# First norm's transposed fp16 copy made by DMA instead of TensorE

**Trace summary.** One profiled execution on the slowest core, in us unless ns is written; L12 is line 12 of the kernel. 1 busy time (PEld: TensorE's weight loads), 2 busy tenths in 40 slices (PEclk: granted clock), 3 DMA queues, 4 the chain that ended last, 5 costly groups with the idle time before them and its releaser, 6 DMA issues.

```text
span 1199.2 us, 16633 instructions; the slowest of 8 cores (1195.3 to 1199.2 us)
## 1 busy us (share of the span) xinstructions
PE 1163.9 (97%) x5876; PEld 547.5 (46%) x5876; DVE 639.4 (53%) x939; ACT 247.0 (21%) x403; POOL 94.7 (8%) x173
## 2 busy tenths in 40 slices
PE   4999999899989999999999999999999999999997
PEld 1444445565444444444444444444444444444443
DVE  0153335655776855565575553455454657743545
ACT  0100101333444422222222222222221000000001
POOL 4010000000000000000000000000023101011000
PEclk8999999999999999999999999999999999999998
DMA  9999999875869955756584664456479915496634
GB/s 132 161 207 258 300 196 249 268 203 127 163 189 250 172 93 87 124 97 99 86 135 78 102 105 75 71 99 103 80 105 140 132 28 81 93 193 153 147 125 176
DMA packets 42992, 170.38 MB, mean 142 GB/s; under 512 B 4512, under 2 KB 5536, under 8 KB 30624
## 3 DMA queue, kind: packets, MB, share of 16 engines
q0 software_dynamic: 27920, 100.67, 52.3%
q1 hardware_dynamic: 14576, 67.30, 16.6%
q10 hardware_dynamic: 416, 1.34, 0.3%
HBM read 253.19 MB, written 16.78 MB: 225 GB/s over the span
## 4 chain that ended last, share of the span: by engine, by line
PE 95%; DMA 2%; DVE 1%; issue 1%; ACT 0%; POOL 0%; DVEq 0%; ACTq 0%; POOLq 0%
PE pb L638 41%; PE pb L728 13%; PE pb L719 11%; PE pb L321 6%; PE pb L317 5%; PE pb L559 3%; PE pb L337 2%; PE pb L413 2%; PE pb L481 2%; PE pb L530 2%; PE pb L349 2%; DMA xch<-xT 2%; PE pb L392 1%; PE pb L377 1%; PE pb L418 1%
## 5 line engine op out<-in xcount | busy, mean ns | idle before, releaser
L638 PE MATMUL pb<-x1T,gq 128*128 128x512 f16 x864 | 192.7, 379 | 0.0
L638 PE MATMUL pb<-tsum,ssum 128*128 128x512 f16 x704 | 159.1, 379 | 0.0
L728 PE MATMUL pb<-dT,h 128*128 128x512 bf16 (+2 forms) x732 | 152.2, 371 | 0.0
L638 PEld LDWEIGHTS pb<-x1T,gq 128*128 128x128 bf16 x864 | 84.5, 98 | 102.0
L728 PEld LDWEIGHTS pb<-dT,h 128*128 128x128 bf16 x732 | 71.2, 98 | 81.1
L638 PEld LDWEIGHTS pb<-tsum,ssum 128*128 128x128 bf16 x704 | 68.9, 98 | 83.1
L966 DVE TENSOR_TENSOR partg<-pb,partg 128x512 f32<-128x512 f32 x60 | 41.4, 691 | 109.3 <-PE pb L638 107.7
L1505 ACT ACTIVATE partg<-partg,gsc 128x512 f32<-128x512 f32 x66 | 47.6, 721 | 166.5 <-DVE partg L966 166.5
L638 PE MATMUL pb<-tsum,gq 128*128 128x512 f16 x352 | 79.6, 379 | 0.0
L638 PE MATMUL pb<-x1T,ssum 128*128 128x512 f16 x352 | 79.6, 379 | 0.0
L321 PE MATMUL pb<-wv,xch 128*128 128x512 bf16 x320 | 70.4, 379 | 0.0
(11 more groups left out here) (164 smaller groups left out, 1288.3 us busy)
## 6 DMA issues: line engine op xcount, KB each, us to landing
gq<-gud POOLq DMA_DIRECT2D x44, 1024.0 KB, 13.0
stg<-wqd SPq DMA_DIRECT2D x16, 1024.0 KB, 22.3
stg<-prd SPq DMA_DIRECT2D x16, 1024.0 KB, 11.3
xch<-xT POOLq DMA_DIRECT2D x30, 512.0 KB, 20.8
w<-dnd POOLq DMA_DIRECT2D x44, 256.0 KB, 8.4
dT<-dnd POOLq DMA_DIRECT2D x22, 512.0 KB, 7.5
y<-xq SPq DMA_DIRECT2D x8, 1024.0 KB, 8.7
x1fd<-y SPq DMA_DIRECT2D x8, 1024.0 KB, 7.1
```

What stands on the lines that cost most here:

```text
L638: mm = pe.matmul(bank[b][:], lhs[:, k * 128:(k + 1) * 128], rhs(k), start=(start and k == 0), stop=(k == 7), skip_group_check=not start)
L728: return pe.matmul(bank[b][:, 0:hi - lo], row[inner(pos), tt // 4][:, (tt % 4) * 128:(tt % 4 + 1) * 128], dT[s % 8][:, pos % 4, lo:hi], st ...
```

**Starting point.**

| | before |
|---|---|
| time, median of 3 | 1200.77 us (1200.14 to 1201.04) |
| profiled execution | 1200.77 us; span of its slowest core 1199.2 us |
| PE busy | 1163.9 us, 97% |
| DVE, ACT, POOL busy | 639.4, 247.0, 94.7 us |
| one eviction of a turned half, ScalarE / VectorE | 1.02 us / 0.69 us, x8 each |
| x load (y<-xq), fp32 row store (x1fd<-y), 1024 KB each | 8.7 us / 7.1 us from issue to landing |
| gate/up weights (gu<-gud, gq<-gud), 1024 KB | 15.9 us / 13.0 us to landing |

**Task.**

```python
x = _layernorm(x + attn(x, WQ, bQ, WK, bK, WV, bV, proj))   # causal, 16 heads summed in one score
x = _layernorm(x + ffn(x, gate_w, up_w, down_w, gate_s, up_s, down_s))

# attn
scores = einsum('btd,bsd->bts', Q, K); attn = softmax(causal(scores)) / sqrt(128); return (attn @ V) @ proj
# ffn, 5632 wide, ternary weights
hdn = silu((xf @ gate_w.T) * gate_s) * ((xf @ up_w.T) * up_s); return (hdn @ down_w.T) * down_s
```

**Change tried.** The fp16 copy is turned by `dma_start_transpose` on the sync queue, from SBUF to SBUF, one call for each tile, ahead of (tiles 7 to 4) or behind (tiles 3 to 0) the tile's fp32 store. TensorE's transposes, their two evictions for each tile and the fp16 identity go. Whoever waited for the evictions now waits for the semaphore `d_x1T`.

```diff
@@ -531,20 +526,6 @@
                                start=(d == 0), stop=(d == 3))
             mm.then_inc(full[b], 1)
 
-        def turn_x1(i):
-            nonlocal nt
-            if i == order[0]:
-                pe.wait_ge(idh_done, 1)
-            pe.wait_ge(x1b_done, place[i] + 1)
-            for h in range(2):
-                b = T_BANKS[nt % len(T_BANKS)]
-                nt += 1
-                pe.wait_ge(free[b], claim(("tx", i, h), b))
-                for d in range(8):
-                    mm = pe.transpose(bankh[b][:, d * 128:(d + 1) * 128],
-                                      x1b[:, (h * 8 + d) * 128:(h * 8 + d + 1) * 128], idh[:])
-                mm.then_inc(full[b], 1)
-
         def ahead(n, h):
             if h == 0:
                 pe.wait_ge(d_gu[n % 4], 16 * (n // 4 + 1))
...
@@ -552,9 +533,7 @@
                 b = 2 * (n % 2) + w
                 pe.wait_ge(free[b], claim(("gu"[w], n) if h else ("p", n, w), b))
                 if n == 0 and h == w == 0:
-                    for i in range(4):
-                        for x in range(2):
-                            pe.wait_ge(*free_of(("tx", i, x)))
+                    pe.wait_ge(d_x1T, 16 * 4)
                 for ct in range(8 * h, 8 * h + 8):
                     mm = pe.matmul(bank[b][:], gu[n % 4][:, w, ct, :], x1T[0][:, ct, :], start=(ct == 0),
                                    stop=(ct % 8 == 7), skip_group_check=(h == 1))
...
@@ -605,14 +584,10 @@
             for c in value_chunks(i)[:2]:
                 turn_p(i, c)
             project(lo, 3, S_BANKS[(ns + 1) % 3])
-            if prev is None:
-                values(i, 2)
-            else:
-                values(i, 2, {i - 2: lambda lo=lo: turn_x1(lo + 1)})
+            values(i, 2)
             prev = i
         project(7, 0, 0)
         project(7, 1, 1)
-        turn_x1(0)
         project(7, 2, 7)
         project(7, 3, 6)
         turn_z(4)
...
@@ -624,11 +599,9 @@
             ahead(n, 0)
             project(i, 2, 7)
             project(i, 3, 6)
-            turn_x1(i + 1)
             ahead(n, 1)
         ahead(4, 0)
         ahead(4, 1)
-        turn_x1(4)
         ahead(5, 0)
         ahead(5, 1)
...
@@ -914,12 +887,6 @@
             ve.tensor_scalar(out=y[:], in0=y[:], scalar1=mv[:, h, 0:1], scalar2=rstd[:, h:h + 1],
                              op0=OP.subtract, op1=OP.mult).then_inc(norm_done, 1)
 
-        def turn_x1(i):
-            b = at["tx", i, 1][0]
-            ve.wait_ge(*full_of(("tx", i, 1)))
-            ve.tensor_copy(x1T[i // 4][:, 8:16, (i % 4) * 128:(i % 4 + 1) * 128],
-                           bankh[b].rearrange("p (d t) -> p d t", d=8)).then_inc(free[b], 1)
-
         def sum_x1(lo, hi):
             nonlocal t_n
             cols = slice((lo - 4) * 128, (hi - 4) * 128)
...
@@ -928,10 +895,7 @@
                 return x1T[tch][:, 8 * kh:8 * kh + 8, cols].rearrange("p (g k) t -> p g k t", g=2)
 
             t1, t2, t4 = (tsum[:, g:g + 2, 0, :, cols] for g in (2, 0, 4))
-            for i in range(lo, hi):
-                for h in range(2):
-                    ve.wait_ge(*free_of(("tx", i, h)))
-                    ve.wait_ge(*free_of(("tx", i - 4, h)))
+            ve.wait_ge(d_x1T, 16 * (place[lo] + 1))
             ve.tensor_sub(t1, x1(1, 0), x1(0, 0)).then_inc(t_done, 1)
             t_n += 1
             ve.wait_ge(t_done, t_n)
...
@@ -1188,13 +1150,11 @@
                     ve.tensor_copy(pxT[:, 4 * kx:4 * kx + 4, :].rearrange("p d t -> p (d t)"),
                                    bank[b][:]).then_inc(free[b], 1)
             else:
-                turn_x1(lo + 1)
                 norm(lo)
             evac_z(i)
             prev = i
         project(7, 0)
         project(7, 1)
-        turn_x1(0)
         project(7, 2)
         project(7, 3)
         stats(7, (0, 1, 2, 3))
...
@@ -1372,15 +1330,8 @@
             if place[i] == 0:
                 se.wait_ge(ptread, z_read(NT - 1))
             else:
-                se.wait_ge(*full_of(("tx", order[place[i] - 1], 1)))
+                se.wait_ge(d_x1T, 16 * place[i])
             se.activation(out=x1b[:], in_=y1[buf1[place[i]]][:], func=AF.Copy).then_inc(x1b_done, 1)
-
-        def turn_x1(i):
-            b = at["tx", i, 0][0]
-            se.wait_ge(*full_of(("tx", i, 0)))
-            se.activation(out=x1T[i // 4][:, 0:8, (i % 4) * 128:(i % 4 + 1) * 128],
-                          in_=bankh[b].rearrange("p (d t) -> p d t", d=8),
-                          func=AF.Copy).then_inc(free[b], 1)
 
         def keep(n):
             for w in range(2):
...
@@ -1689,6 +1635,11 @@
                 sp.wait_ge(exp_done, exp_last(4))
             sp.dma_start(out=y1[b][:], in_=xq[i]).then_inc(d_xq[b], 16)
 
+        def turn_x1(i):
+            sp.wait_ge(x1b_done, place[i] + 1)
+            sp.dma_start_transpose(out=x1T[i // 4][:, :, (i % 4) * 128:(i % 4 + 1) * 128],
+                                   in_=x1b[:]).then_inc(d_x1T, 16)
+
         def store_x1(i):
             b = buf1[place[i]]
             sp.wait_ge(norm_done, place[i] + 1)
...
@@ -1720,16 +1671,21 @@
         load_xq(0)
         load_xq(1)
         store_x1(3)
+        turn_x1(3)
         load_xq(2)
         store_x1(2)
+        turn_x1(2)
         load_xq(3)
         store_x1(1)
+        turn_x1(1)
         load_xq(4)
         store_x1(0)
+        turn_x1(0)
         load_xq(5)
         load_xq(6)
         load_xq(7)
         for i in (7, 6, 5, 4):
+            turn_x1(i)
             store_x1(i)
         for ch in range(4):
             if ch == 0:
```

More of the change, by code:

```diff
@@ L157, in build_program @@
     idb = small("idb", [128], BF16, 2)
-    idh = sb("idh", [128], F16, 205.25)
     mx = small("mx", [2, 8])
@@ L174, in build_program @@
     bankb = [b[:].bitcast(BF16) for b in bank]
-    bankh = [b[:].bitcast(F16) for b in bank]
     def sem(name):
@@ L205, in build_program @@
         "tw_done", "sw_done", "group_done", "b1_done", "ca_done", "join_done", "mul_done"))
-    idh_done, t_done, s_done, sil_done, h_done, e_done = (sem(nm) for nm in (
-        "idh_done", "t_done", "s_done", "sil_done", "h_done", "e_done"))
+    d_x1T, t_done, s_done, sil_done, h_done, e_done = (sem(nm) for nm in (
+        "d_x1T", "t_done", "s_done", "sil_done", "h_done", "e_done"))
     c_done, k_done = sem("c_done"), sem("k_done")
@@ L462, in last_chunk, with values @@
             mm.then_inc(ptread, 1)
-        def values(i, ahead, hooks=None):
-            hooks = hooks or {}
+        def values(i, ahead):
             cs = value_chunks(i)
@@ L483, in values @@
                     mm.then_inc(ptread, 1)
-                if m in hooks:
-                    hooks[m]()
         def turn_z(i):
@@ L1137, in ve_program @@
         ve.tensor_sub(bkh[:, :, 1], bkc[:], bkh[:, :, 0]).then_inc(bkh_done, 1)
-        ve.wait_ge(d_c["idb"], 16)
-        ve.tensor_copy(idh[:], idb[:]).then_inc(idh_done, 1)
         evac_v(6, 0)
@@ L1460, in se_program @@
                     norm_a(3)
-                if prev is not None and m == i - 2:
-                    turn_x1(lo + 1)
                 if prev is not None and m == i:
```

**Predicted.** TensorE was taken to bound the kernel where the change acts: -10.5 us of TensorE work and waits, +6.7 for tile 0, +1.5 for slips and delayed weight loads, sum -2.3 us; predicted 1198.3 us, range 1190 to 1212.

**Outcome.** The kernel now needs 2.0% more time.

The changed kernel took 1227.18 us median (1217.70 to 1426.29 over 4 runs) against 1200.90 us before (4 runs): ratio 1.0195, 95% interval 1.0121 to 1.0269, so slower by about 2%. The profiled execution took 1227.93 us.

A forecast was written before the change was run, and what follows sets the result against it.

The forecast's parts named there:

- Landing of 8 to 12 us, likeliest 10: Each of the eight added 512 KB DMA transposes was estimated to land in 8 to 12 us, likeliest 10.
- Tiles 7 to 4 mostly hide in 10 us of slack, 1.5 us for what slips: Late transposes have about 10 us before anything needs them; slips and weight loads delayed by added traffic cost 1.5 us.
- TensorE bounds the stretch, so its transposes are time saved, 10.5 us of 11.6: From 370 us on TensorE is always busy; removing transposes and eviction waits gains 11.6 us gross, 10.5 trusted.
- 3.1 us of waits for the evictions are part of the gain: From 280 to 425 us, attention transposes waited 3.1 us for banks held by the removed evictions; counted as gain.
- Tile 0 lies on the path and costs 6.7 us: First matmul needing all four tiles comes a 10 us landing after the fp16 copy; 3.3 sufficed before, so 6.7 later.
- The stated way to the other side: Landings of 18 us or more under full DMA engines, tile 0 costing 15 us: 1215 us; slower by over 0.2%: 0.35.

**Why the prediction was wrong.**

The forecast was 1198.3 us, slightly faster, with a range up to 1212 us and a chance of 0.50 for faster. The kernel is 1.95% slower. The main cause: DMA transposes of tiles 7 to 4 run beside 1024 KB loads of gate and up weights and 1024 KB stores, and in that company one of them may take 18 to 38 us to land in place of 4.5 (called a crawl here); the slowest core then waits. With tiles 3 to 0 alone turned by DMA the kernel took 1205.09 us against 1202.05 (ratio 1.0031); with tiles 7 to 4 alone it took 1222.54 to 1237.20 us (ratio 1.0235).

- **Landing of 8 to 12 us, likeliest 10: wrong as a single figure.** It was estimated from two medians of plain transfers on the same queue. The measured time depends on what else is under way: 4.4 to 5.3 us for tiles 3 and 0, with no weight load beside, 16.5 to 24.5 us for tile 2, issued while the last of a burst of four weight loads was under way, and 4.3 to 37.9 us for tile 4. All but four of the 32 late transposes in the changed kernel's profile (four tiles on eight cores) landed within 14.3 us; the time is set by the worst of them, not by their median.
- **Tiles 7 to 4 mostly hide in 10 us of slack, 1.5 us for what slips: wrong, and this is the step that failed.** The price was 23.6 us on the slowest core, where the last transpose took 33.2 us: VectorE waited for it before the sums, TensorE for the bank that VectorE empties behind them. By the same path it was 14.8 and 16.0 us on two more cores, and on four others 5.6 to 12.5 us through ScalarE, whose next fp16 copy had to wait for the single copy buffer and held back the bank that it empties. Both paths had been named. The slack was a little smaller than 10 us: in the kernel in which the later weight loads wait for the last transpose, landings of 9.3 to 9.6 us for tile 5 made TensorE wait 1.6 to 2.2 us.
- **TensorE bounds the stretch, so its transposes are time saved, 10.5 us of 11.6: right that it bounds, wrong in the saving.** Count from the end of the first tile's fp16 copy to the end of the core: 902.0 to 902.4 us on every core before. In the kernel with the later weight loads held back, the three cores on which no late transpose took over 10.1 us needed 902.7, 903.5 and 903.8 us, so nothing was won even there. On the best of them TensorE was rid of 8.5 us of transposes and 3.7 us of waits, and in their place got waits of 10.4 us in all (2.2 and 1.9 us for attention banks, 4.1 us for tile 0, 1.6 and 0.6 us behind late tiles) and 1.6 us of lower clock.
- **3.1 us of waits for the evictions are part of the gain: they went, and others came.** On the slowest core of the changed kernel TensorE waited 3.0 us behind ScalarE, whose copy for tile 1 had waited 8.6 us for tile 2's landing. It waited 1.9 us behind VectorE, which had waited 5.2 us for x rows: their load stood in the sync queue behind tile 2's transpose, which held the queue for 16.73 us, and was issued at 333.98 us, where it was at 329.11 before. This hold on the queue was not in the sum.
- **Tile 0 lies on the path and costs 6.7 us: right in kind, mis-sized, and one term missing.** It landed in 4.6 to 5.0 us; by the forecast's own reckoning, in which 3.3 us were enough before, a landing of 4.7 costs 1.4 us. (The row gives 357.39 us for the first matmul, not 357.36, and the sum as written gives 1198.5 us; neither changes anything.) TensorE, there sooner than before, waited 3.9 us on the slowest core. What followed was not in the sum: the granted clock was 0.76 of full speed over 356 to 370 us, and the 32 matmuls that took 7.07 us before now took 10.02 us.

```profile
357.56 10.02 PE L538 MATMUL pb<-x1T,gu 128*128 128x512 f16 x32 [3.86 <-DMA x1T<-x1b]
```

- **The stated way to the other side, landings of 18 us or more under full DMA engines and 1215 us, is what happened** in kind, in another place than tile 0. It got too little weight: DMA shares of 0.95 and 1.01 in exactly this stretch were read from the profile and turned into 1.5 us.

For core 1, the slowest, the sum closes. Its first matmul on tiles 0 to 3 started at 357.56 us, where the same core had 356.79 before: 0.8 (waits of 3.0, 1.9 and 3.9 us came, 3.7 us of waits and 4.2 us of transposes went). Low clock after it: 10.02 - 7.07 = 3.0. Waits for ScalarE's bank: 1.6. Wait for VectorE's bank: 23.6. Low clock behind that: 24 matmuls in 8.27 us where 24/32 of 7.07 = 5.3 would do, 3.0. Four late groups of transposes that TensorE no longer does: -4.2. Together 27.8 us; the core's span grew from 1198.5 to 1226.4 us, by 27.9.

What stays open is why the DMA engines crawl. In the crawl of core 1 they were shown busy for 0.79 of the time at 121 GB/s (before, 0.95 at 202 GB/s, from 370 to 400 us), and the third and fourth 1024 KB weight loads took 27.8 and 27.9 us to land themselves, where the same loads beside plain stores took 9.3 to 14.2 us on the eight cores before the change. So it comes with the transposes. It does not need the stores in the transposes' queue (with the stores issued by ScalarE one transpose still took 37.8 us), nor any late store (with none one still took 24.7 us).

What is issued while the transpose is under way goes with it. In the changed kernel's profile tile 4 took 12.8 to 33.2 us on the four cores that issued it by 403.13 us, and there two weight loads were issued before it landed. On the four that issued it at 405.41 us or later it took 4.5 to 6.3 us, with one weight load already under way and none issued before it landed. That is not enough for a crawl: with the stores held back, tile 4's transpose had one or two weight loads issued under it on every core and landed in 6.9 to 13.3 us. Two measures each kept every late transpose under 15 us in the one profiled execution: holding back the weight loads after the second (ratio 1.0099), and holding back the stores. That the crawl needs two or more other large transfers at once fits all of these and was not isolated; with crawls this irregular, one execution without any proves little.

The Trainium skill, page "Advanced Engine Details and Errata", section "X-Bar Transpose (TRN2)", says that transposing DMAs are as fast as regular ones and expects 350 to 400 GB/s; by that a tile of 512 KB would take about 1.4 us, an estimate that leaves out the fixed part of a landing. Undisturbed, this case's transposes took 4.4 to 5.3 us to landing, while plain stores of 1024 KB, twice the bytes, landed in 3.9 us at best; in company transposes took up to 37.9 us. So the measurement decides against the page here.

**What to carry to other kernels.**

Moving work from a full engine to DMA exchanges a fixed price for one that depends on the traffic beside it: look at the DMA share of the very stretch, and take the wait at the worst landing over all cores, not at a median. Where a transfer has a consumer within ten microseconds, and in-order engines stand behind that consumer, a late landing is paid in bank releases far from the data. Ask also what stands in the issuing queue behind the new transfer. A wait of a few microseconds on TensorE can cost more than itself: here the clock was lower behind a wait of 3.9 us, and that cost 3.0 us more.

**What was unexpected.**

- A DMA transpose of 128x2048 fp16 holds the issuing queue: 2.0 to 2.2 us when the DMA engines were quiet (tile 3), mostly 6 to 8 us beside a weight load, and 12 to 19 us for tile 2. The plain transfers of the same queue show 0.3 to 0.8 us each. The sync queue of core 1:

```profile
296.55 2.14 SPq L1640 DMA_TRANSPOSE x1T<-x1b  x1
...
317.09 16.73 SPq L1640 DMA_TRANSPOSE x1T<-x1b  x1
...
391.70 7.34 SPq L1640 DMA_TRANSPOSE x1T<-x1b  x1
399.14 0.52 SPq L1646 DMA_DIRECT2D x1fd<-y  x1
```

- It is chance-like from core to core. In one execution tile 4's transpose took 4.5 us on one core and 33.2 us on another, and the kernel that was uniform to 4 us over its cores became uneven by 21 us.
- The transfers beside a crawling transpose crawl as well: the two weight loads issued under it on core 1 at 407.84 and 414.75 us took 27.8 and 27.9 us.
